# Seven token tiles turned by transposing DMA transfers instead of TensorE, with three buffers for x

## The diff under test

For tiles 8 to 14 TensorE no longer turns x2. ScalarE writes the fp16 high part of x2, untransposed, into a split buffer (`split_hi`), VectorE writes the low part (`split_lo`), each in two halves of 1024 columns, and SyncE issues four transposing DMA transfers of 128x1024 fp16 per tile from the split buffer into a turned buffer (`turn`); there are two split buffers and two turned buffers, in space that the 8-bit ctx of the second batch has left. The score of tile t - 2, instead of that of t - 1, is now taken during tile t, and that of tile 14 in the second part. Tile 15 is still turned by TensorE. From tile 10 on x has three buffers, and the load of tile t + 2 is issued when tile t - 1 is finished.

```diff
...
         q2 = r_big[:, 0:KP * 2 * N].rearrange("p (k e n) -> p k e n", k=KP, e=2)
         c8 = r_big[:, KP * 2 * N:].bitcast(U8).rearrange("p (k e n) -> p k e n", k=KP, e=2)
         codes0 = r_big[:, 6 * 2 * N:8 * 2 * N].bitcast(U8)[:, 0:C * NB]
-        xt = [r_x[:, 0:D], r_x[:, D:2 * D]]
+        xt = [r_x[:, 0:D], r_x[:, D:2 * D], r_big[:, KP * 2 * N + 6 * D:KP * 2 * N + 8 * D].bitcast(F32)]
+        turned = [region.rearrange("p (h v k t) -> p h v k t", h=2, v=2, k=KT // 2)
+                  for region in (r_big[:, KP * 2 * N + 4 * D:KP * 2 * N + 6 * D], r_xT)]
         x1 = r_x1[:, :]
         x2 = r_x2[:, :]
         xT = r_xT[:, :].rearrange("p (h v k t) -> p h v k t", h=2, v=2, k=KT // 2)
+        split = [r_big[:, KP * 2 * N + h * 2 * D:KP * 2 * N + (h + 1) * 2 * D].rearrange("p (v m) -> p v m", v=2)
+                 for h in range(2)]
         stage = [region.rearrange("p (e n) -> p e n", e=2)
                  for region in (r_ctx[:, 0:N], r_ctx[:, N:2 * N], r_xT[:, :].bitcast(F32), r_x1[:, :])]
         q1T = [r_q1T[:, h * K:(h + 1) * K] for h in range(2)]
...
             h = (i - 1) // 2
             return [(p, h, 2)] if i % 2 == 0 else [(p, h, 0), (p, h, 1)]
+        SPLIT = range(TB, T - 1)
+        def x_at(t):
+            return (t.t - TB) % 3 if isinstance(t.t, int) and t.t >= TB + 2 else t.odd
+        def x_times(t):
+            if isinstance(t.t, int) and t.t >= TB + 2:
+                return (t.t - TB) // 3 + (1 if x_at(t) == 2 else TB // 2 + 1)
+            return t.half + 1
+        def turned_by_pe(t):
+            return 4 * (t if t <= TB else TB + t - (T - 1))
+        def turned_by_dma(t):
+            return 64 * (t - TB)
         def walk(engine, tile, first, last):
             pairs = (last - first + 1) // 2
...
             def load_x(t, h):
                 cols = slice(h * D // 2, (h + 1) * D // 2)
-                sp.dma_start(xt[t.odd][:, cols], x_v[t.t][:, cols]).then_inc(x_loaded[t.odd][h], 16)
+                sp.dma_start(xt[x_at(t)][:, cols], x_v[t.t][:, cols]).then_inc(x_loaded[x_at(t)][h], 16)
             def load_ctx(b, k, h):
...
             tile(Tile(0), more_ctx=True, at_once=True)
             walk(sp, lambda t: tile(t, more_ctx=True), 1, 6)
             tile(Tile(7), at_once=True)
-            tile(Tile(8), at_once=True)
-            walk(sp, lambda t: tile(t), 9, 12)
-            tile(Tile(13))
+            sp.wait_ge(q2_act, sum(not q2_by_dve(*i) for i in HALVES))
+            sp.wait_ge(q2_dve, sum(q2_by_dve(*i) for i in HALVES))
+            load_x(Tile(10), 0)
+            load_x(Tile(10), 1)
+            halves(Tile(8), False, True)
+            def turn(t, h):
+                sp.wait_ge(lo_ready, t.t * 4 + 2 * h + 2)
+                if t.t > TB:
+                    sp.wait_ge(xT_stored, 16 * (t.t - 1))
+                    sp.wait_ge(score_done, t.t - 1)
+                for v in range(2):
+                    sp.dma_start_transpose(turned[t.odd][:, h, v, :, :], split[t.odd][:, v, h * D // 2:(h + 1) * D // 2]).then_inc(xT_turned, 16)
+            def split_tile(t):
+                sp.wait_ge(x1_written, t.t * 4)
+                for h in range(2):
+                    if t.t + 2 < T:
+                        load_x(Tile(t.t + 2), h)
+                for h in range(2):
+                    turn(Tile(t.t - 1), h)
+                    sp.wait_ge(x1_written, t.t * 4 + (2 * h + 2))
+                    store_x1(t, h)
+                sp.wait_ge(xT_turned, turned_by_dma(t.t))
+                sp.dma_start(xT_half[t.t], turned[1 - t.odd].rearrange("p h v k t -> p (h v k t)")).then_inc(xT_stored, 16)
+            for t in range(9, 14):
+                split_tile(Tile(t))
             def load_operand(n):
...
             sp.wait_ge(xT_stored, 16 * 13)
             for n in range(4):
                 load_operand(n)
-            tile(Tile(14), more_x=False)
+            split_tile(Tile(14))
             sp.wait_ge(q1_turned, T)
             sp.dma_start(bias_0, bias[0:NB].partition_broadcast(P)).then_inc(bias_0_loaded, 16)
             sp.wait_ge(x1_written, 4 * 15)
             for n in range(6, 10):
                 for r in rows_of(n):
                     load_codes(r)
-            tile(Tile(15), more_x=False)
+            split_tile(Tile(15))
             store_xT(Tile(15), 0)
             sp.wait_ge(x1_stored, 32 * T)
             sp.wait_ge(x2_ready, T)
...
             def quantise(t):
-                act.wait_ge(x_loaded[t.odd][0], t.half * 16 + 16)
-                act.wait_ge(x_loaded[t.odd][1], t.half * 16 + 16)
+                act.wait_ge(x_loaded[x_at(t)][0], x_times(t) * 16)
+                act.wait_ge(x_loaded[x_at(t)][1], x_times(t) * 16)
                 act.wait_ge(ln1_ready, t.t + 1)
                 wait(act, q1_turned, t.t)
-                nc.scalar.activation(q1[:, :], xt[t.odd], ACT.Identity, bias=ab1[:, 2:3],
+                nc.scalar.activation(q1[:, :], xt[x_at(t)], ACT.Identity, bias=ab1[:, 2:3],
                                      scale=ab1[:, 0:1]).then_inc(q1_ready, 1)
             def drain_q1T(t):
...
             def drain_hi(t, g):
-                act.wait_ge(x2_turned, t.t * 4 + (g + 1))
+                act.wait_ge(x2_turned, turned_by_pe(t.t) + (g + 1) if isinstance(t.t, int) else t.t * 4 + (g + 1))
                 if g == 0:
                     wait(act, xT_stored, t.t * 16)
                 nc.scalar.activation(xT[:, g // 2, 0, g % 2 * 4:g % 2 * 4 + 4, :], x_ps[g % 2].rearrange("p (k t) -> p k t", k=4),
...
             drain_hi(Tile(7), 2)
             drain_hi(Tile(7), 3)
             drain_q1T(Tile(9))
-            walk(act, tile, 9, 14)
-            tile(Tile(15), last=True)
+            def split_hi(t, h):
+                if t.t == TB and h == 0:
+                    act.wait_ge(q2_dve, sum(q2_by_dve(*i) for i in HALVES))
+                if t.t >= TB + 2:
+                    act.wait_ge(xT_turned, turned_by_dma(t.t - 1))
+                act.wait_ge(x2_ready, t.t + 1)
+                cols = slice(h * D // 2, (h + 1) * D // 2)
+                nc.scalar.activation(split[t.odd][:, 0, cols], x2[:, cols], ACT.Copy).then_inc(hi_ready, 2)
+            def split_tile(t, last=False):
+                before = Tile(t.t - 1)
+                if t.t - 2 in SPLIT:
+                    act.wait_ge(lo_ready, 4 * t.t - 4)
+                normalise(before)
+                split_hi(before, 0)
+                split_hi(before, 1)
+                if not last:
+                    quantise(Tile(t.t + 1))
+                    drain_q1T(Tile(t.t + 1))
+            for t in range(9, 16):
+                split_tile(Tile(t), last=t == 15)
+            act.wait_ge(lo_ready, 4 * T - 4)
             def set_bank(n):
                 s, name, p = STEPS[n]
...
                 pe.wait_ge(lo_ready, t.t * 4 + 4)
+                if isinstance(t.t, int) and t.t in SPLIT:
+                    pe.wait_ge(xT_turned, turned_by_dma(t.t + 1))
+                if isinstance(t.t, int) and t.t > TB:
+                    pe.wait_ge(score_kept, t.t)
+                xT = turned[t.odd] if isinstance(t.t, int) and t.t in SPLIT else turned[1]
                 for k in range(KT):
                     pe.matmul(s_ps[:, 0:2 * NCL], xT[:, k // 8, 0, k % 8, :], cw[:, k, :], start=(k == 0), stop=False)
                 for k in range(KT):
...
             USUAL = ((1, 7), (2, 7), (3, 4), (3, 7))
             LATE = ((2, 3), (3, 2), (3, 5), (4, 0))
-            def tile(t, last=False, steps=USUAL):
+            def tile(t, last=False, steps=USUAL, turns=True):
...
                 for n in range(4):
                     wait(pe, x1_written, t.t * 4 + (n - 3))
                     for k in range(KP):
-                        if (n, k) == steps[0]:
+                        if turns and (n, k) == steps[0]:
                             turn_x2(before, 0)
                             turn_x2(before, 1)
-                        if (n, k) == steps[1]:
+                        if turns and (n, k) == steps[1]:
                             turn_x2(before, 2)
                             turn_x2(before, 3)
                         if (n, k) == steps[2] and not last:
                             turn_q1(Tile(t.t + 1, 0, 1 - t.odd))
-                        if (n, k) == steps[3]:
+                        if turns and (n, k) == steps[3]:
                             score(before)
+                        if not turns and (n, k) == (1, 3) and t.t - 2 in SPLIT:
+                            score(Tile(t.t - 2))
                         for e in range(2):
                             mm = product(t, k, e, n)
                     mm.then_inc(main_done, 1)
-                if steps[3] == (4, 0):
+                if turns and steps[3] == (4, 0):
                     score(before)
             def tile_by_pairs(t, groups, between, ready):
...
             tile_by_pairs(Tile(8), [[0, 1, 2, 3], [4], [5], [6, 7]], between_8, lambda k, h: q2_wait(pe, 1, k, h))
```

(39 more changed lines are left out.)

## What the kernel has to compute

```python
def fake_quant(x, scale, zp):
    q = jnp.clip(jnp.round(x / scale + zp), 0.0, 255.0)
    return (q - zp) * scale

# 1: cross attention part
x = x + jnp.matmul(fake_quant(layernorm(x), x1_scale, x1_zp), fake_quant(ctx_4096, x2_scale, x2_zp))

# 2: feed-forward part, on every token
x2 = layernorm(x).reshape(-1, 2048)
cw = expand(centroids, codebooks)                  # 32 class weights of 2048
dots = x2 @ cw.T
mu, var = mean(dots, -1), variance(dots, -1)
soft = softmax((dots - mu) * rsqrt(var + 1e-05) * ln_weight)
m = soft > 0.5
qmask, cmask = any(m, axis=-1), any(m, axis=0)     # of tokens, of classes
W = expand(codes, codebooks)                       # 2048 x 2048
y = (x2 @ W.T + bias) * (qmask[:, None] & repeat(cmask, 64)[None, :])
x = x + y
```

## The kernel as it stood

| | before |
|---|---|
| median of 3 runs | 1005.21 us (1004.49 to 1007.56) |
| profiled execution: its own time, its span | 1005.49 us, 1003.7 us |
| mean granted TensorE clock | 0.993 of full speed |
| TensorE matmul (PE) busy | 941.3 us, 94% of the span |
| VectorE (DVE) busy | 664.9 us, 66% |
| ScalarE (ACT) busy | 344.6 us, 34% |
| GpSimd (POOL) busy | 54.7 us, 5% |
| DMA, share of 16 engines | 59.0%, 195 GB/s of HBM traffic |
| chain that ended last, by engine | PE 74%, DMA 10%, DVE 9%, ACT 2% |

### Profiler output for the unedited kernel

One profiled execution on the slowest core, in us unless ns is written; L12 is line 12 of the kernel. 1 busy time (PEld: TensorE's weight loads), 2 busy tenths in 40 slices (PEclk: granted clock), 3 DMA queues, 4 the chain that ended last, 5 costly groups with the idle time before them and its releaser, 6 DMA issues.

```text
span 1003.7 us, 13671 instructions
## 1 busy us (share of the span) xinstructions
PE 941.3 (94%) x5123; PEld 424.0 (42%) x5123; DVE 664.9 (66%) x1052; ACT 344.6 (34%) x430; POOL 54.7 (5%) x158
## 2 busy tenths in 40 slices
PE   0668999989999999999999999999999999999998
PEld 0224555544555553333333333334444444444443
DVE  5788787777666536477887556657677476674733
ACT  2883444593545322223332223323112121121200
POOL 0021111220101010000000000000000000000000
PEclk9989999999999999999999999999999999999999
DMA  7998888636557556666676575444535534455332
GB/s 217 411 353 286 312 289 311 227 126 210 168 209 237 219 194 210 188 188 189 201 217 188 177 247 168 126 152 121 168 119 196 158 115 168 140 175 177 96 100 78
DMA packets 67833, 196.58 MB, mean 196 GB/s; under 512 B 7712, under 2 KB 8992, under 8 KB 63392
## 3 DMA queue, kind: packets, MB, share of 16 engines
q1 hardware_dynamic: 67776, 195.81, 59.0%
HBM read 136.99 MB, written 58.79 MB: 195 GB/s over the span
## 4 chain that ended last, share of the span: by engine, by line
PE 74%; DMA 10%; DVE 9%; issue 3%; ACT 2%; SPq 1%; POOL 1%; DVEq 0%; ACTq 0%; POOLq 0%
PE ps L1158 57%; PE ps L990 9%; DMA r_ctx<-in_ctx 7%; PE ps L1129 5%; DVE r_big L1204 2%; DVE r_mid L1214 2%; DMA x2T_spill<-r_mid 1%; PE ps L974 1%; DVE r_mid L1226 1%; ACT r_big L817 1%; DMA r_x<-in_L_ffn_codebooks 1%; DVE stats L1217 1%; DMA r_x<-in_x 1%; DVE r_x L1293 0%; DMA r_ctx<-x2T_spill 0%
## 5 line engine op out<-in xcount | busy, mean ns | idle before, releaser
L990 PE MATMUL ps<-r_big,r_q1T 128*128 128x512 f16 x1024 | 238.9, 386 | 5.8 <-DVE r_mid L1214 3.2
L1158 PE MATMUL ps<-r_big,r_ctx 128*128 128x512 f16 x768 | 179.5, 380 | 0.9 <-DVE r_x L1472 0.9
L990 PEld LDWEIGHTS ps<-r_big,r_q1T 128*128 128x128 f16 x1024 | 99.0, 99 | 120.0 <-issue 12.4
L1158 PEld LDWEIGHTS ps<-r_big,r_ctx 128*128 128x128 f16 x768 | 68.8, 98 | 105.3 <-issue 31.7
L1158 PE MATMUL ps<-r_big,r_x 128*128 128x512 f16 x480 | 104.9, 379 | 0.8 <-issue 0.8
L1158 PE MATMUL ps<-r_big 128*128 128x512 f16 x480 | 104.9, 379 | 0.0
L1424 DVE TENSOR_TENSOR r_big<-ps,r_big 128x512 f16<-128x512 f32 x72 | 49.8, 691 | 74.4 <-ACT r_big L922 73.9
L1158 PE MATMUL ps<-w,r_ctx 128*128 128x512 f16 x384 | 87.0, 379 | 0.1
L922 ACT ACTIVATE r_big<-ps 128x512 f16<-128x512 f32 x72 | 43.0, 597 | 125.8 <-PE ps L1129 125.7
L915 ACT ACTIVATE r_q1T<-ps 128x512 f32<-128x512 f32 x32 | 19.0, 593 | 169.7 <-PE ps L1158 169.7
L1158 PEld LDWEIGHTS ps<-r_big,r_x 128*128 128x128 f16 x480 | 46.8, 98 | 57.7 <-ACT ps L898 1.3
(11 more groups left out here) (158 smaller groups left out, 1094.6 us busy)
## 6 DMA issues: line engine op xcount, KB each, us to landing
r_ctx<-in_ctx SPq DMA_DIRECT2D x24, 1024.0 KB, 8.5
r_ctx<-x2T_spill SPq DMA_DIRECT2D x48, 512.0 KB, 4.3
r_x<-in_x SPq DMA_DIRECT2D x32, 512.0 KB, 4.4
x_spill<-r_mid SPq DMA_DIRECT2D x32, 512.0 KB, 5.1
x2T_spill<-r_mid SPq DMA_DIRECT2D x16, 1024.0 KB, 5.6
r_ctx<-x_spill SPq DMA_DIRECT2D x48, 256.0 KB, 3.9
out<-r_ctx SPq DMA_DIRECT2D x48, 256.0 KB, 3.6
r_mid<-codes_u SPq DMA_DIRECT2D x34, 256.0 KB, 4.7
```

The costliest lines, as they stand in the source:

```text
L990: return pe.matmul(ps[:, n, :], lhs[:, k, :, e], q2[:, k, e, n * NB:(n + 1) * NB], start=(k == 0 and e == 0), stop=(k == KP - 1 and e == 1))
L1158: mm = pe.matmul(ps[:, bank(n), :], x[k][:, v, :], w[:, k, u, :], start=(name == "P4" and k == 0 and i == 0), stop=(k == 7 and i == 2), sk ...
```

## Expected

TensorE was taken to set the pace from 247 to 360 us. Taking off 12.2 us for seven tiles' transposes and giving back about 1.5 us for queued stores and loads gave 994.5 us, range 990 to 1020 us.

## On the chip

New time over old: 0.988, so faster.

| | after |
|---|---|
| median of 4 runs | 994.61 us (992.55 to 996.74), beside 1005.77 us before |
| ratio to before | 0.988, 95% interval 0.9863 to 0.9897 |
| profiled execution: its own time, its span | 996.74 us, 994.9 us |
| PE busy | 929.7 us, 93% of the span |
| DMA, share of 16 engines | 64.5% |

The kernel is 11.2 us faster; the forecast was 994.5 us. The lines of the kernel after that answer to the earlier trace rows, groups by line from 247 to 360 us: the transposes of x2 are down from 104 to the 16 of tile 15, and the products, which had no idle time before them, now have 1.7 us, ended by ScalarE's drain of the turned q1.

A forecast was written before the change was run, and what follows sets the result against it.

The forecast's parts named there:

- seven times 1.74 = 12.2 us: TensorE in seven tiles: removing two 0.87 us transpose pieces per tile from the chain saves 12.2 us.
- The steady tile: TensorE's chain: the period per tile falls by 1.74 us, from 16.87 to about 15.13 us.
- stay, only later: TensorE: the 32 score matmuls remain in its stream at a later place; no time change counted.
- a term put at nothing: ScalarE and VectorE: two larger operations replace four small drains each, about the same work, none onto the path.
- The give-back: DMA queue: stores and the last tiles' loads queue behind the turns, costing about 1.5 us.
- The third x buffer: SyncE: it takes the loads of x out of the way of the new waits; no separate size given.
- The danger: DMA queue: turning at 14.4 us per MB needs 23.0 us per tile, losing 43 us: 1048 us; slower 0.27.
- the 6.5 us: DMA queue: a 15.13 us period less 8.6 us of loads and spills leaves 6.5 us for the turns.

## Review

### Why the prediction was right

**The main cause.** TensorE was full in tiles 10 to 15, and sixteen float32 transposes per tile, 1.74 us of its stream, went to the DMA queue. Run beside each other, the changed kernel took 995.51 us, the kernel before 1006.26 us, and the changed kernel with only those transposes put back, their results read by nobody, 1008.04 us. The 12.5 us between the first and the last are the gain and more; on balance the deeper buffers and larger operations are worth nothing without the freed TensorE time. In each of tiles 10 to 14 the transposes put back cost 1.75 us, as the prediction had counted. Its total of seven times 1.74 = 12.2 us is met by chance: in tile 9 they cost 3.25 us, where they also waited for their input, and in tile 15 nothing, where they filled a wait.

**The steady tile: right in kind, too large.** The prediction let a tile fall from 16.87 to 15.13 us; it fell to 15.64 us. The step that failed is that the 32 small score matmuls "stay, only later" and that nothing of ScalarE's work comes onto the path, a term put at nothing. With the score moved away, only eight products (1.73 us) stand between TensorE's turn of q1 and the next tile, and ScalarE's drain of the turned q1 takes 1.97 us; the idle time of 0.33 us and the restart cost 0.5 us per tile. With the score back at the tile's end the tile took 15.13 us.

**The first tile: a gain that was missed.** Tile 9 fell by 6.2 us, not 1.7 us; 0.86 us of that is a score moved to the next tile. The trace before shows the rest: the one xT buffer was being spilled, ScalarE's drain waited for it, TensorE idled 1.85 us, and the granted clock, 1.00 until then, was 0.66 from 243 to 248 us. Beyond the work that a steady tile holds (16.88 us), the tile lost 4.05 us: 1.85 us idle and 2.2 us of slower work. In the changed kernel nothing on TensorE in tile 9 waits for that spill. Whether the second turned buffer or the missing transposes deserve the credit is not shown: no run has taken the buffer away, and the transposes put back were drained by nobody.

**The give-back: right size, other place.** The 1.5 us set aside for stores and loads behind the turns was nearly met, by another wait: TensorE waits in tile 15 for the turns of tile 13 (1.05 us in the first profile, 1.65 us in the second), which stand behind four loads of operands. With plain copies in place of the turns, a kernel that leaves out the turning, tile 15 was 1.7 us shorter and the time 992.57 us. Beside it stands the 0.5 us in each of six tiles, about 3 us, which the prediction did not have. The sum came out at 994.6 us because that loss and tile 9's gain nearly cancel: - 12.2 - 4.05 + 2.9 + 1.4 + 0.3 = - 11.7 us (turns, tile 9, drains, tile 15, second part). The forecast to a tenth of a microsecond is luck; the 1.74 us per steady tile are not.

**The third x buffer: right, and worth more than said.** Without it, with each load of x issued as in the kernel before and so behind the turns on SyncE, the kernel took 1013.64 us, 7 us slower than before the change.

**The danger: rightly seen, but at another place.** The prediction asked whether a turned megabyte fits the 6.5 us that it counted as left of a tile. In the steady tile it does: with plain copies in place of the turns the tile stayed at 15.64 us, and with the score moved back it took 15.13 us with the turns in it. What the turns do load is SyncE, which issues them in order, and what stands behind them there. With the turns of five tiles doubled the kernel took 1021.73 us, VectorE waiting up to 7.13 us for stores of x1 behind them; and with 3.9 us taken off TensorE's part by moving the score, the time stayed at 994.62 us, since the last tile's turns landed no earlier. TensorE and the transfers now end this part together.

The Trainium skill, page "Advanced Engine Details and Errata", section "X-Bar Transpose (TRN2)", says that transposing transfers are as fast as ordinary ones. That would put the changed kernel level with its copying variant. In the time the two were 2.9 us apart, with overlapping intervals. In the queue the traces show otherwise: the DMA share of tiles 10 to 14 was 1.01 with turns and 0.76 with copies of the same bytes. An estimate from these shares is 1.01 x 15.64 = 15.8 us of DMA work per tile against 0.76 x 15.64 = 11.9 us for about 4 MB, so about 6.9 us for the turned megabyte where a plain one takes about 3 us. It takes the share for time, which it is only as far as packets do not wait for each other.

### What to carry to other kernels

Work taken off a full engine gains what its pieces on the chain measure, but look at what those pieces, and any small piece moved with them, were covering: here a 0.86 us score had hidden the end of another engine's drain, and TensorE stood idle for 0.33 us per tile when it was gone. When work goes to a DMA queue that is issued in order, move the loads that feed the next step ahead of it, and look what else stands behind it: here loads of x (1013.64 us without the third buffer) and stores of x1 closed loops through several engines. And after such a move ask at once which resource ends the stage now: 3.9 us more on TensorE were worth nothing here.

### What the runs showed of the hardware

In the changed kernel a transposing transfer of 256 KB held SyncE for 1.24 us at least, 1.51 to 1.65 us in the median and for over 4 us behind other loads; the plain copy of the same bytes held it for 0.57 to 0.60 us in the median. In tiles 10 to 14 the kernel with 20 turned transfers shows 19,886 packets under 512 B, the one with copies 719, so a turned transfer is about 960 small packets more.

TensorE's granted clock fell after some of its waits, and what followed paid: 0.66 from 243 to 248 us, soon after a wait of 1.85 us, in the kernel before, 0.54 in the 6.3 us after one of 3.46 us with the score moved back, while after one of 2.31 us in the kernel that turned twice the next 34 products took their usual 7.50 us. In that kernel it was 0.50, the lower of its two levels (1.2 of 2.4 GHz), from 253 to 258 us, behind 5.15 us of waiting, and 0.98 in the 5 us after:

```profile
248.00:253.00 5.00, 0.00 (x0) 0.00 (x0) 0.00 (x0) 4.21 (x4) 0.61 (x4) 0.84 1.06 235
253.00:258.00 5.00, 4.90 (x41) 2.62 (x42) 3.69 (x4) 0.00 (x0) 0.00 (x0) 0.50 0.95 307
258.00:263.00 5.00, 5.00 (x24) 2.23 (x23) 2.64 (x7) 0.00 (x0) 0.00 (x0) 0.98 1.13 277
```

In the changed kernel the idle 0.33 us per tile left it at 1.00. The Trainium skill, page "TensorE: Matmul & The Clock Gate", section "What's actually happening", names these two levels and says that idling returns the engine to the lower one; the trace agrees.
